# State recurrence by two chunks, a reordered first pair and a later x1 addition in a retention and attention kernel on eight cores

## What was changed

Three parts. The recurrence works on U in strided halves: the even chunks are copied to their places in Mf, the odd ones take gamma^128 times the even before them, three steps with gamma^256 link each odd state to the one two before, and one operation adds what is missing to the even states; 12 operations in place of 15. In the first attention pair the order of groups is q0 q1 q2 k0 q3 k1 ..., and its last 13 gate steps come two to a chunk over seven chunks, in place of five to a chunk over three; the reload of the q weights waits for the moved group. In the second sequence x1, its statistics and ScalarE's small operations come one step later in `prep`, and the gates are stepped at 3 of 8 places instead of 4.

```diff
+FIRST = GROUPS[:3] + (GROUPS[4], GROUPS[3]) + GROUPS[5:]
-    return LAST if A == NPAIR - 1 else GROUPS
+    return LAST if A == NPAIR - 1 else FIRST if A == 0 else GROUPS
@@ run
     for i in range(48):
-        for _ in range(5 if i < 3 else 0):
+        for _ in range(2 if i < 7 else 0):
             gate(0)
         step("proj", 0)
...
-            if A < NPF and (A < NPF - 1 and i % 2 == 0 or A == NPF - 1 and i < 14):
+            if A < NPF and (A < NPF - 1 and i % 8 in (0, 2, 6) or A == NPF - 1 and i < 14):
                 gate(1)
@@ gpsimd proj
-                        if now is not None and now % 4 == 0 and c == 0 and i + 2 < 3 * NPAIR:
+                        if now in reload and c == 0 and i + 2 < 3 * NPAIR:    # reload = (0, 5 if A == 0 else 4, 8)
-                                g.wait_ge(s["gt"], 32 * i)
+                                g.wait_ge(s["gt"], A * 96 + 8 * now)
@@ vector ret (rec now counts 12 for a pair; the waits of the others follow)
-                for c in range(15):
-                    if c % 8 == 0:
-                        v.wait_ge(s["um"], q * 2 + c // 8 + 1)
-                    u_ = UP[c // 8][:, (c % 8) * 64:(c % 8 + 1) * 64]
-                    if c == 0:
-                        v.tensor_copy(out=Mf[:, 0:64], in_=u_).then_inc(s["rec"], 1)
-                    else:
-                        v.wait_ge(s["rec"], q * 15 + c)
-                        v.scalar_tensor_tensor(out=Mf[:, c * 64:(c + 1) * 64], in0=Mf[:, (c - 1) * 64:c * 64],
-                                               scalar=g128[:, p:p + 1], in1=u_, op0=OP.mult,
-                                               op1=OP.add).then_inc(s["rec"], 1)
+                for u in range(2):
+                    v.wait_ge(s["um"], q * 2 + u + 1)
+                    U = UP[u].ap().rearrange("p (c j) -> p c j", c=8)
+                    even, odd, n = (slice(0, 8, 2), slice(1, 8, 2), 8) if u == 0 else (slice(8, 13, 2), slice(9, 14, 2), 6)
+                    v.tensor_copy(out=M[:, even], in_=U[:, 0:n:2]).then_inc(s["rec"], 1)
+                    n_rec[0] += 1
+                    stated()
+                    state(M[:, odd], M[:, even], g1, U[:, 1:n:2])
+                    for c in (3, 5, 7) if u == 0 else (9, 11, 13):
+                        stated()
+                        state(M[:, c], M[:, c - 2], g2, M[:, c])
+                    stated()
+                    if u == 0:
+                        state(M[:, 2:7:2], M[:, 1:6:2], g1, U[:, 2:7:2])
                     else:
+                        state(M[:, 8:15:2], M[:, 7:14:2], g1, U[:, 0:7:2])
@@ vector prep
                     yield
+                    if b:
+                        yield
                     if t < NT:
...
                         v.tensor_tensor(out=xs[n % 3][:, :], in0=xs[n % 3][:, :], in1=tmp[:, :],
                                         op=OP.add).then_inc(s["x1"], 1)
                     yield
+                    if b and t >= 2:
+                        next(ring)
...
@@ scalar prep: after the exponential of the logits
+                    if b:
+                        yield
                     if t < NT:
                         inverse_std(n, t)
...
-                    yield
+                    if not b:
+                        yield
                     if t < NT:
                         sc.wait_ge(s["nmr"], m + 1)
```

More of the change, by code:

```diff
@@ L98, in make_consts @@
     c["c_gq"] = gq.reshape(128, NP * 128).astype(np.float32)
-    c["c_g128"] = g128.astype(np.float32)
+    c["c_g128"] = np.concatenate([g128, g128 ** 2], axis=1).astype(np.float32)
     c["c_kdec"] = np.power(gamma[None, :], 127.0 - s[:, None]).astype(np.float32)
@@ L249, in build @@
         identb = sb(top, "identb", [128, 128], BF16)
-        g128 = sb(top, "g128", [128, NP], F32)
+        g128 = sb(top, "g128", [128, 2 * NP], F32)
         kdec = sb(top, "kdec", [128, NH], F32)
@@ L349, in build @@
         NCONST = 6
+        NREC = 12
         def hi_landed(eng, n):
@@ L760, in proj @@
                     for c in range(5):
-                        i = A * 3 + (now // 4 if now is not None else 0)
-                        if now is not None and now % 4 == 0 and c == 0 and i + 2 < 3 * NPAIR:
+                        reload = (0, 5 if A == 0 else 4, 8)
+                        i = A * 3 + (reload.index(now) if now in reload else 0)
+                        if now in reload and c == 0 and i + 2 < 3 * NPAIR:
                             if i:
-                                g.wait_ge(s["gt"], 32 * i)
+                                g.wait_ge(s["gt"], A * 96 + 8 * now)
                             else:
@@ L932, in ret @@
                 if q:
-                    te.wait_ge(s["rec"], q * 15)
+                    te.wait_ge(s["rec"], q * NREC)
                 else:
@@ L1028, in att @@
                 if A == 0:
-                    te.wait_ge(s["rec"], 240)
+                    te.wait_ge(s["rec"], 2 * NP * NREC)
                     te.wait_ge(s["sm"], 128)
@@ L1185, in ret, with state, stated @@
                     v.wait_ge(s["mb"], 4 * q)
-                for c in range(15):
-                    if c % 8 == 0:
-                        v.wait_ge(s["um"], q * 2 + c // 8 + 1)
-                    u_ = UP[c // 8][:, (c % 8) * 64:(c % 8 + 1) * 64]
-                    if c == 0:
-                        v.tensor_copy(out=Mf[:, 0:64], in_=u_).then_inc(s["rec"], 1)
-                    else:
-                        v.wait_ge(s["rec"], q * 15 + c)
-                        v.scalar_tensor_tensor(out=Mf[:, c * 64:(c + 1) * 64], in0=Mf[:, (c - 1) * 64:c * 64],
-                                               scalar=g128[:, p:p + 1], in1=u_, op0=OP.mult,
-                                               op1=OP.add).then_inc(s["rec"], 1)
+                g1, g2 = g128[:, p:p + 1], g128[:, NP + p:NP + p + 1]
+                M = Mf.ap().rearrange("p (c j) -> p c j", c=15)
+                n_rec = [q * NREC]
+                def state(out, first, scalar, second):
+                    v.scalar_tensor_tensor(out=out, in0=first, scalar=scalar, in1=second, op0=OP.mult,
+                                           op1=OP.add).then_inc(s["rec"], 1)
+                    n_rec[0] += 1
+                def stated():
+                    v.wait_ge(s["rec"], n_rec[0])
+                for u in range(2):
[3 more added lines that the diff above has]
+                    v.tensor_copy(out=M[:, even], in_=U[:, 0:n:2]).then_inc(s["rec"], 1)
+                    n_rec[0] += 1
+                    stated()
[6 more added lines that the diff above has]
+                        state(M[:, 2:7:2], M[:, 1:6:2], g1, U[:, 2:7:2])
+                    else:
+                        state(M[:, 8:15:2], M[:, 7:14:2], g1, U[:, 0:7:2])
                 yield
@@ L1304, in prep @@
                     yield
-                    if t >= 2:
-                        next(ring)
-                    yield
+                    if not b:
+                        if t >= 2:
+                            next(ring)
+                        yield
                     yield
@@ L1556, in ret @@
                     c0, c1 = half * 8, min(half * 8 + 8, 15)
-                    sc.wait_ge(s["rec"], q * 15 + c1)
+                    sc.wait_ge(s["rec"], q * NREC + (12 if half else 6))
                     for hh in range(2):
```

## The program it belongs to

```python
# retention: 16 heads of 64, gamma = 1 - 2 ** (-5 - h)
q, k, v = split(layernorm(x) @ W_qkv)
ret = einsum('bhtd,bhsd->bhts', q, k) * decay          # gamma ** (t - s), causal
r = einsum('bhts,bhsd->bhtd', ret, v) + einsum('bhtd,hde->bhte', q, past_kv) * 1024
x = x + groupnorm(r)                                   # over heads, rows and columns
# attention: H = 8 heads, E = 5 experts, DH = 64, K = 3
xn = layernorm(x)
ss, sd = sigmoid(xn @ Ws), sigmoid(xn @ Wd)            # [b, t, H, E]
ms, md = topk_mask(ss, K), topk_mask(sd, K)
q = einsum('bthed,bthe->bhtd', xn @ Wq,  sd * md)
k = einsum('bthed,bthe->bhtd', (xn @ Wkv)[0], ss * ms)
v = einsum('bthed,bthe->bhtd', (xn @ Wkv)[1], ss * ms)
out = softmax(q @ k.T / 8) @ v
y = x + einsum('bthem,bthe->btm', (out @ Wo), md)
```

## The kernel as it stood

| | before |
|---|---|
| time, median (lowest) of 3 | 1759.05 us (1756.96) |
| profiled execution | 1758.06 us |
| its span, slowest core (fastest) | 1756.2 us (1745.6) |
| granted TensorE clock of the cores | 0.993 to 0.997 |
| TensorE busy (matmul) | 1659.9 us, 95% |
| VectorE busy | 1060.7 us, 60% |
| ScalarE busy | 1017.2 us, 58% |
| GpSimd busy | 918.3 us, 52% |

### Its profile

How to read it: one execution, slowest core, us unless ns; L and a number is a source line. 1 busy time by engine, 2 the same in 40 slices (tenths; PEclk the granted TensorE clock), 3 DMA queues, 4 the chain that set the end, 5 groups by cost and what they waited for, 6 DMA issues and landing times.

```text
span 1756.2 us, 50719 instructions; the slowest of 8 cores (1745.6 to 1756.2 us)
## 1 busy us (share of the span) xinstructions
PE 1659.9 (95%) x17609; PEld 1041.5 (59%) x17789; DVE 1060.7 (60%) x2181; ACT 1017.2 (58%) x1819; POOL 918.3 (52%) x1164
## 2 busy tenths in 40 slices
PE   4999999988989999999999999999999999999987
PEld 3656656665656666666566666656655555555454
DVE  7565655688885544565646545556666666653466
ACT  4555556767620177767667655555655554665674
POOL 2133225768546777778777645445454444334232
PEclk9999999999999999999999999999999999999999
DMA  9799966999942345556644213222333331310546
GB/s 230 135 172 177 176 107 125 219 218 199 195 91 46 75 108 116 106 116 127 121 84 106 58 23 58 46 37 40 48 77 74 70 73 50 78 48 26 162 149 205
DMA packets 267994, 191.85 MB, mean 109 GB/s; under 512 B 201698, under 2 KB 242788, under 8 KB 267748
## 3 DMA queue, kind: packets, MB, share of 16 engines
q1 hardware_dynamic: 227844, 143.63, 35.0%
q0 software_dynamic: 39904, 44.96, 17.3%
HBM read 152.24 MB, written 41.94 MB: 111 GB/s over the span
## 4 chain that ended last, share of the span: by engine, by line
PE 72%; DVE 9%; issue 7%; ACT 5%; SPq 2%; POOL 2%; DMA 2%; DVEq 0%; ACTq 0%; POOLq 0%
PE PJ L998 42%; PE PJ L876 7%; PE U L1056 5%; PE S L1043 4%; ACT P L1672 4%; PE PJ L885 4%; PE RB L1043 3%; PE PJ L1066 2%; DVE Mf L1194 2%; DVE prod L1333 2%; DMA rr<-rd 1%; DVE st L1125 1%; DVE sd L1160 1%; DVE zs L1431 1%; PE PJ L1094 1%
## 5 line engine op out<-in xcount | busy, mean ns | idle before, releaser
L998 PE MATMUL PJ<-wF,xn 128*128 128x512 bf16 (+3 forms) x6043 | 891.3, 299 | 28.1 <-DVE prod L1333 12.4
L998 PEld LDWEIGHTS PJ<-wF,xn 128*128 128x128 bf16 x6144 | 514.5, 98 | 350.7 <-issue 104.5
L1333 DVE TENSOR_TENSOR prod<-PJ,gatesf 128x512 bf16<-128x512 f32 (+3 forms) x768 | 349.3, 486 | 473.5 <-PE PJ L998 469.4
L1672 ACT ACTIVATE P<-S,bias 128x512 bf16<-128x512 f32 x512 | 323.7, 683 | 417.3 <-PE S L1043 408.6
L732 POOL TENSOR_TENSOR acc<-prod 128x256 f32<-128x256 bf16 x192 | 130.9, 682 | 409.3 <-DVE prod L1333 407.7
L876 PE MATMUL PJ<-xn,wB 128*128 128x512 bf16 x972 | 233.6, 383 | 8.1 <-issue 2.3
L1056 PEld LDWEIGHTS U<-va,P 128*128 128x128 bf16 x4096 | 156.2, 98 | 41.3 <-issue 11.2
L1672 ACT ACTIVATE P<-PJ,bias 128x512 bf16<-128x512 f32 x256 | 178.4, 697 | 0.0
L1672 ACT ACTIVATE P<-RB,bias 128x512 bf16<-128x512 f32 x256 | 176.1, 688 | 0.0
L1056 PE MATMUL U<-va,P 128*128 128x65 bf16 x4096 | 168.4, 194 | 0.9 <-DVE oall L1397 0.9
L876 PEld LDWEIGHTS PJ<-xn,wB 128*128 128x128 bf16 x1024 | 93.2, 99 | 105.5 <-issue 7.6
(11 more groups left out here) (124 smaller groups left out, 2093.0 us busy)
## 6 DMA issues: line engine op xcount, KB each, us to landing
xs<-x SPq DMA_DIRECT2D x51, 512.0 KB, 4.9
wF<-Wkv POOLq DMA_DIRECT2D x32, 640.0 KB, 8.8
x1d<-xs SPq DMA_DIRECT2D x32, 512.0 KB, 5.3
wB<-Wqkv POOLq DMA_DIRECT2D x48, 256.0 KB, 9.0
wF<-Wq POOLq DMA_DIRECT2D x16, 640.0 KB, 10.2
x1s<-x1d SPq DMA_DIRECT2D x17, 512.0 KB, 4.1
y<-x1s SPq DMA_DIRECT2D x17, 512.0 KB, 5.0
rr<-rd SPq DMA_DIRECT2D x32, 256.0 KB, 4.6
```

The costliest lines, as they stand in the source:

```text
L998: mm = te.matmul(ps[:, o:o + c1 - c0], xn[b][:, a * T + t * 128:a * T + (t + 1) * 128], wF[kind][:, a * 640 + c0:a * 640 + c1], start=(a = ...
L1333: v.tensor_tensor(out=prod[gc % 3][:, i % 2 * 640 + c0:i % 2 * 640 + c1].rearrange("p (e j) -> p e j", j=64), in0=ps[:, o:o + c1 - c0].rea ...
L1672: sc.activation(out=P[f % 4][hh][:, :], in_=SR[(2 * k + hh) % 4][:, :], func=AF.Exp, bias=bias[:, b0 + hh:b0 + hh + 1], scale=0.125).then_ ...
```

## On the chip

The kernel now needs 1.3% more time.

The kernel became slower by 1.26%: the ratio of the changed kernel to the one before is 1.0126, with a 95% interval of 1.0111 to 1.0141. Its profiled execution took 1783.25 us.

A forecast was written before the change was run, and what follows sets the result against it. TensorE was taken as the bound, busy 1660 of 1756 us; gains of 1 + 4.5 + 3 = 8.5 us off 1759.05 gave about 1751 us. If not faster, 1761 us; over 2% either way would need 35 us.

The forecast's parts named there:

- the recurrence: State recurrence of each pair of heads: twelve operations instead of fifteen, VectorE's time about the same, at most 1 us gained.
- the gates and the moved group: First attention pair: TensorE's wait behind bunched gate steps goes and half the clock's shortfall returns, about 4.5 us.
- the later x1 addition: Second sequence: nearly all of VectorE's 13.3 us wait for GpSimd goes, and 3 of TensorE's 6.5 us.
- the clock's shortfall: First attention pair: granted clock 0.96 over 47 us, a shortfall of 1.9 us, half counted as coming back.
- The case in which the kernel would not become faster: Later x1 addition delays statistics, normalisation stands before the exponentials, new TensorE waits cancel the gates' gain: 1761 us; no chance given.

## Looking back

### Why the prediction was wrong

It had said 1751 us, from three gains: 1 us from the recurrence, 4.5 us from the gates and the moved group, 3 us from the later x1 addition. The kernel became slower instead, by 1.26%.

- **The recurrence: this step failed.** It was priced by counting operations and columns: twelve instead of fifteen, four of them wide, hence VectorE's time as before and a gain of at most 1 us. The count was right, the wide ones took 0.41 to 0.48 us, but the six short steps of a pair were taken at the 0.28 us of the old ones, although they no longer read their second tensor from PSUM. With both tensors in SBUF such a step is held while GpSimd runs an instruction, and in some cases over several in a row. This is the main cause of the loss: the 54 short steps from 240 us on took 994 ns on average instead of 280, up to 5.26 us for one, TensorE's wait for the state's copy grew from 1.3 to 17.5 us, and its granted clock from 240 to 480 us fell from 0.99 to 0.95. Put alone into the kernel before, the new recurrence made it 1.67% slower; taken out of the changed kernel, it left it 0.19% faster than before. The same recurrence with the odd sums kept in PSUM, an operation more, took 1753.56 us, 0.30% less than before. The old serial recurrence with its second tensor first copied to SBUF took 1820.91 us, of which the copies explain at most about 17 us by an estimate from their times. And with a wait given to GpSimd, so that two of its multiplications came after the recurrence, the changed kernel took 1759.62 us with VectorE's program untouched.
- **Why so little for the first sequence.** There GpSimd has only its three q multiplications and the weights' DMA issue beside the recurrence, and the short steps came after the issue, beside the multiplications. They were held for one instruction at a time, at most 1.01 us, and took 423 ns on average. TensorE had other work: the last recurrence of that sequence started 0.4 us later than before. In the second sequence GpSimd's products, bias additions and low halves form rows with the multiplications, and on the slowest core six steps that started during a DMA issue of GpSimd or right after it were held for 3.24 to 5.26 us. They hold 28 of the 44 us lost in held steps, and the last recurrence started 27.5 us late.
- **The gates and the moved group: too large.** A wait of 3.6 us for VectorE's products and half of the clock's shortfall from 480 to 527 us were to come back, 4.5 us in all. With the old recurrence put back in the changed kernel, the single wait of 3.2 us was gone, but two shorter ones of up to 1.6 us came in its stretch, 2.9 us in place of 3.6, and the granted clock from 480 to 527 us stayed at 0.96. By these rows the 4.5 us were about 0.7 us of wait and no clock.
- **The later x1 addition: right by the waits.** VectorE's wait for GpSimd was to go nearly whole, and 3 of TensorE's 6.5 us with it. With the old recurrence put back in the changed kernel, VectorE's wait for GpSimd in front of the addition fell from 13.3 to 0.9 us, and TensorE's waits for products and scores from 600 to 1060 us from 6.5 to 1.8 us, 4.7 us against the 3 said.
- These two parts together gave 0.19% of 1759 us, 3.3 us (interval 0.9 to 5.8), against 7.5 us forecast. No run had one of them without the other, so how the 3.3 us divide is read from the waits and not shown.
- **The case in which the kernel would not become faster** had been sought in the x1 addition and priced at 1761 us. No weight was given to the part with the smallest forecast gain, whose operands had changed place. The sign was in the trace of the kernel before: a subtraction of the gates on two tensors in SBUF took 272 to 3851 ns there (over four widths; the widest took 371 ns at the least and 3851 at the most).

The Trainium skill (SBUF — State Buffer, section "Who interferes with whom") states that a VectorE instruction with two SBUF inputs contends with a GpSimd instruction that reads SBUF, and that one with at most one SBUF input outside the two-port modes does not. The runs here agree: 280 ns with the second tensor in PSUM, 994 ns with it in SBUF. The same page (section "Summary: rules for kernel authors") states that of two such instructions the second one to issue blocks until the first finishes. Most held steps agree, such as two of the first sequence that ended 0.09 us after the multiplication that was running. The long ones differ, and the measurement decides: a step was held for 5.26 us, over five of GpSimd's instructions in a row, of which the longest takes about 1.2 us.

That the time lost beyond TensorE's longer waits is the lower clock was read from the stretches only; no run kept the clock while the steps were held. That a step is held over a whole row only when it starts during a DMA issue of GpSimd or right after it was read from the traces: no run moved the DMA issue, and why such a step stays held is open.

### What to carry to other kernels

When a rewrite turns an operand from PSUM into SBUF, look at what GpSimd does at that time before counting operations: a short VectorE operation with both tensors in SBUF on the path to TensorE can cost many times its own duration (here 5.26 us for one of 0.28 us), and fewer such operations can be slower than more with one tensor in PSUM (here 12 for a pair of heads against 13). In the profile a mean far above the minimum for one shape, with VectorE shown as busy and not as idle, is the sign; compare the maximum in the tile's view. The cure may be an operand left in PSUM (here 1753.56 us) or an order in which GpSimd starts later (here 1759.62 us).

### What was unexpected of the hardware

A step of VectorE that needs 0.28 us was held for up to 5.26 us, longer than any single instruction of GpSimd beside it: the two products (2.08 us for two) and three q multiplications (3.40 us for three) ran back to back behind a DMA issue, and the step ended 0.1 us after them. In another place, beside the same three multiplications, two steps in turn got through after one multiplication each. A step was also held for 1.26 us, from 307.68 us on, while GpSimd did nothing but issue a weights' DMA. The held time is shown as VectorE's busy time, so that VectorE's busy time rose by 38.8 us while it had 48 instructions fewer. GpSimd's q multiplications took their usual 1.17 us meanwhile.
